# Layer 0's attention with its pieces in another order: maxima turned between two products, the keys' copy later, the second query eviction from memory on VectorE

**Trace summary.** One profiled execution on the slowest core, in us unless ns is written; L12 is line 12 of the kernel. 1 busy time (PEld: TensorE's weight loads), 2 busy tenths in 40 slices (PEclk: granted clock), 3 DMA queues, 4 the chain that ended last, 5 costly groups with the idle time before them and its releaser, 6 DMA issues.

```text
span 2277.1 us, 39221 instructions
## 1 busy us (share of the span) xinstructions
PE 2033.6 (89%) x14917; PEld 1256.3 (55%) x14922; DVE 1672.2 (73%) x2787; ACT 1239.7 (54%) x2916; POOL 666.2 (29%) x520
## 2 busy tenths in 40 slices
PE   7797888888876799999989999999999988799796
PEld 3454555556544444444456666666666656577643
DVE  5887576675878799956157777777778767676688
ACT  2456867868655466555533333333333366677585
POOL 0306768667665624000000000000000013244463
PEclk7898999998987899999999999999999999899997
DMA  4241000000000357454586666666666660000002
GB/s 125 62 114 52 2 1 2 1 1 3 20 20 1 103 215 263 198 222 177 197 244 193 204 192 196 205 190 197 205 188 198 204 207 1 1 1 1 1 1 74
DMA packets 134331, 255.34 MB, mean 112 GB/s; under 512 B 17868, under 2 KB 62785, under 8 KB 134017
## 3 DMA queue, kind: packets, MB, share of 16 engines
q1 hardware_dynamic: 113616, 185.05, 27.1%
q10 hardware_dynamic: 20529, 67.79, 7.5%
HBM read 169.28 MB, written 82.44 MB: 111 GB/s over the span
## 4 chain that ended last, share of the span: by engine, by line
PE 58%; DVE 23%; ACT 12%; issue 4%; DMA 2%; POOL 1%; SPq 1%; ACTq 0%; DVEq 0%; POOLq 0%
PE ps L483 55%; DVE arena L1005 8%; DVE arena L1014 7%; ACT arena L1956 5%; DVE arena L1008 4%; PE ps L491 3%; ACT arena L1705 3%; DVE arena L1021 2%; DVE arena L1011 1%; ACT arena L1964 1%; SPq L2151 1%; ACT arena L1806 1%; DMA arena<-share_scratch 1%; DMA arena<-in_Wk 1%; DVE arena L1024 0%
## 5 line engine op out<-in xcount | busy, mean ns | idle before, releaser
L483 PE MATMUL ps<-arena 128*128 128x512 f16 (+11 forms) x13703 | 1904.7, 297 | 128.6 <-ACT arena L1705 43.0
L483 PEld LDWEIGHTS ps<-arena 128*128 128x128 f16 (+6 forms) x13708 | 1113.6, 102 | 837.3 <-issue 114.9
L1005 DVE TENSOR_TENSOR arena<-arena 128x512 f32<-128x512 f32 (+6 forms) x991 | 721.8, 762 | 141.2 <-ACT arena L1914 92.4
L1705 ACT ACTIVATE arena<-ps,arena 128x512 f32<-128x512 f32 (+3 forms) x512 | 342.1, 686 | 196.9 <-PE ps L483 165.9
L1005 DVE TENSOR_TENSOR arena<-ps,arena 128x512 f16<-128x512 f32 (+9 forms) x440 | 238.1, 567 | 247.0 <-ACT arena L1709 105.7
L2021 POOL TENSOR_TENSOR arena<-arena 128x4 f32<-128x4 f32 (+3 forms) x50 | 84.2, 1684 | 1101.7 <-DVE arena L1008 1100.7
L1914 ACT CAST arena<-arena 128x512 f16<-128x512 f32 x256 | 158.2, 618 | 435.2 <-DVE arena L1005 429.9
L2060 POOL TENSOR_TENSOR arena<-arena 128x512 f16<-128x512 f32 (+1 forms) x288 | 345.9, 1222 | 99.6 <-ACT arena L1705 98.2
L1705 ACT ACTIVATE arena<-ps 128x512 f16<-128x512 f32 (+1 forms) x512 | 273.9, 605 | 72.8 <-PE ps L483 68.8
L491 PE MATMUL ps<-arena 128*128 128x128 f32 (+3 forms) x1214 | 197.8, 293 | 110.0 <-DVE arena L1014 36.4
L1011 DVE SCALAR_TENSOR_TENSOR arena<-ps,arena 128x512 f32<-128x512 f32 (+5 forms) x270 | 185.3, 689 | 116.2 <-PE ps L483 77.8
(11 more groups left out here) (82 smaller groups left out, 452.9 us busy)
## 6 DMA issues: line engine op xcount, KB each, us to landing
wide_scratch<-arena ACTq DMA_DIRECT2D x128, 512.0 KB, 2.6
arena<-share_scratch SPq DMA_DIRECT2D x512, 128.0 KB, 3.8
arena<-wide_scratch SPq DMA_DIRECT2D x128, 512.0 KB, 4.8
mq_scratch<-arena SPq DMA_DIRECT2D x16, 308.0 KB
vw_scratch<-arena SPq DMA_DIRECT2D x32, 154.0 KB
arena<-mq_scratch SPq DMA_DIRECT2D x16, 308.0 KB, 5.6
arena<-vw_scratch SPq DMA_DIRECT2D x8, 576.0 KB, 6.4
arena<-in_x SPq DMA_DIRECT2D x4, 1024.0 KB, 9.4
```

The costliest lines, as they stand in the source:

```text
L483: return e.matmul(o, l, r, start=start, stop=stop, skip_group_check=True)
L1005: return e.tensor_tensor(o, a, b, op)
L1705: return e.activation(o, i, f, bias=bias, scale=scale)
```

**Starting point.**

- median of 3 runs: 2281.51 us (2277.84 to 2286.36)
- the profiled execution: 2279.03 us
- its span, first to last instruction: 2277.1 us
- TensorE busy: 2033.6 us (89%)
- VectorE busy: 1672.2 us (73%)
- ScalarE busy: 1239.7 us (54%)
- GpSimd busy: 666.2 us (29%)
- mean granted TensorE clock: 0.944

**Computes.**

```
xn = layernorm(x);  q = xn @ Wq.T;  k, v = concat(ctx @ Wkv.T, xn @ Wlkv.T)      # 4 heads of 64
qn = rmsnorm(q) * 64**-0.5;  kn = rmsnorm(k)
attn = softmax(where(mask, qn @ kn.T, -big))                                     # 1024 queries, 77 + 1024 keys
x = x + tanh(g) * ((attn @ v) @ Wo.T + bo)
```

**Patch.** The pieces get other positions in `front`, `setup` and `routing`. The ScalarE copy of NR becomes a piece of its own, ND, 2.2 steps behind NR. QB(h) is turned between MX(h+1, 0) and MX(h+1, 1), into bank 1 for head 0 and bank 3 for the others. The ScalarE eviction of line 1807 is gone; VectorE copies the upper 64 partitions of QA to QB in memory instead, behind the operation that makes the low half, and a bank with queries is free after QA and the low half. Of the routing, the pieces of the first six half batches start 12 steps later and stand 5.8 steps apart instead of 6.5, and the sort starts 9 steps later with 1.35 steps between exchanges instead of 1.5.

```diff
+    def qb_bank(h):
+        return 3 if h else 1
+
     def front(b):
         o = []
-        for tg, (st, no, tu, pj, gap, rn, nr, tr) in enumerate(((-4, -1, 3, 7, 2.6, 16.8, (21, 22.5), (32, 34.8)),
-                                                               (0, 8, 17, 24, 2, 32, (37, 39), (40, 43)))):
-            o += [(st, "ST", b, tg), (no, "NO", b, tg), (tu, "TU", b, tg, 0), (tu + 1, "TU", b, tg, 1)]
+        for tg, (st, no, tu, pj, gap, rn, nr, tr, trg) in enumerate(((-4, -1, 6.6, 10, 2.5, 20, (23.5, 25), (32, 35.2), (0.8, 1.2)),
+                                                                    (0, 8, 20.2, 24, 2, 32, (37, 38.6), (40.6, 43.8), (0.8, 0.9)))):
+            o += [(st, "ST", b, tg), (no, "NO", b, tg), (tu, "TU", b, tg, 0), (tu + 0.7, "TU", b, tg, 1)]
...
             for w in range(2):
-                o += [(nr[w], "NR", b, tg, w)] + [(tr[w] + 0.7 * h, "TR", b, tg, 4 * w + h) for h in range(4)]
-        for h, (p, gap) in enumerate(((46, 1.2), (57, 1.2), (67.5, 1.25), (79, 1.35))):
-            o += [(p - 2, "KM", b, h)] + [(p + gap * m, "MX", b, h, m) for m in range(9)]
-            o += [(p + 8 * gap + 0.9, "NEG", b, h), (p + 8 * gap + 3, "QB", b, h)]
+                o += [(nr[w], "NR", b, tg, w), (nr[w] + 2.2, "ND", b, tg, w)]
+                o += [(tr[w] + trg[w] * h, "TR", b, tg, 4 * w + h) for h in range(4)]
+
+        for h, (first, second, gap, qb) in enumerate(((46, 47.1, 1.1, 57.4), (55.8, 58.8, 1.05, 68.8), (67.2, 70.2, 1.05, 80.2),
+                                                      (81.4, 82.65, 1.25, 94.6))):
+            o += [(first - 2, "KM", b, h), (first, "MX", b, h, 0)] + [(second + gap * m, "MX", b, h, m + 1) for m in range(8)]
+            o += [(second + 7 * gap + 0.8, "NEG", b, h), (qb, "QB", b, h)]
...
-        late = [(-35, "C5", 0), (-34.7, "C5", 1), (-34.3, "C5D", 0), (-34, "C5D", 1),
-                (-33.6, "C5", 2), (-33.3, "C5", 3), (-32.8, "C5D", 2), (-32.5, "C5D", 3)]
+        late = [(-32.8, "C5", 0), (-32.6, "C5", 1), (-32.4, "C5D", 0), (-32.2, "C5D", 1),
+                (-32, "C5", 2), (-31.8, "C5", 3), (-31.6, "C5D", 2), (-31.4, "C5D", 3)]
...
-            p = 216 + (2 + 6.5 * n if n < 6 else 54 if n == 6 else 90)
+            p = 216 + (14 + 5.8 * n if n < 6 else 54 if n == 6 else 90)
...
-        o += [(216 + 32, "SP", 0)]
+        o += [(216 + 41, "SP", 0)]
         ex = [(lv, k) for lv in range(10) for k in range(lv + 1)]
-        o += [(216 + 33.5 + 1.5 * n, "SX", 0) + x for n, x in enumerate(ex[:28])]
+        o += [(216 + 42.5 + 1.35 * n, "SX", 0) + x for n, x in enumerate(ex[:28])]
...
-            empty[bk] = [("qc" if w else "ka", 4 * g + h + 1), ("ql" if w else "kb", 4 * g + h + 1)]
+            empty[bk] = [("qa" if w else "ka", 4 * g + h + 1), ("ql" if w else "kb", 4 * g + h + 1)]
...
         def QBT(b, h):
-            bk = 1 + 2 * (h % 2)
+            bk = qb_bank(h)
...
                 stt(QA[64:128, h, c0:c0 + 512], bank(bk)[64:128], g2[64:128], QA[64:128, h, c0:c0 + 512], ALU.mult,
                     ALU.subtract).then_inc(S["ql"], 1)
+                cp(QB[0:64, h, c0:c0 + 512], QA[0:64, h, c0:c0 + 512]).then_inc(S["qc"], 1)
...
                 e.activation(QA[:, h, c0:c0 + 512], bank(bk), ACT.Copy, scale=g2).then_inc(S["qa"], 1)
-                e.activation(QB[0:64, h, c0:c0 + 512], bank(bk)[0:64], ACT.Copy, scale=g2[0:64]).then_inc(S["qc"], 1)
```

More of the change, by code:

```diff
@@ L1811, in QBT @@
             W.wait_ge("mt", 4 * b + h + 1)
-            e.copy(QB[64:65, h, :], bank(1 + 2 * (h % 2)).bitcast(F16)[64:65, :]).then_inc(S["qm"], 1)
+            e.copy(QB[64:65, h, :], bank(qb_bank(h)).bitcast(F16)[64:65, :]).then_inc(S["qm"], 1)
         def SCO(b, t):
@@ L1876, in SS @@
             e.copy(SC[:, 512 * q:512 * q + 512], bank((2, 3, 0, 1)[q])).then_inc(S["fb"], 1)
-        do = {"C2": C2, "C3S": C3S, "C5": C5, "PT": PT, "PU": PU, "PV": PV, "TU": TU, "EV": EV, "VH": VH, "NR": NR, "TR": TR, "QB": QBT, "SC": SCO,
+        do = {"C2": C2, "C3S": C3S, "C5": C5, "PT": PT, "PU": PU, "PV": PV, "TU": TU, "EV": EV, "VH": VH, "ND": NR, "TR": TR, "QB": QBT, "SC": SCO,
               "PA": PA, "RT": RT, "RC": RC, "SP": SPT, "W1": weight, "EP": EP, "SS": SS}
```

**Outcome.** The edit saved 0.8% of the run time.

The changed kernel takes 2265.56 us (median of 8 runs, 2255.37 to 2274.73) beside 2283.1 us for the kernel before (8 runs, 2277.84 to 2286.36) on the same chip: ratio 0.992, 95% interval 0.9897 to 0.9943. A second set gave 2266.41 beside 2283.86, ratio 0.9934 (0.9917 to 0.995). So the change wins 17.5 us: faster, as forecast, and inside the stated range, but less than half of the 38 us forecast. The profiled execution took 2256.28 us (span 2254.4, mean granted clock 0.952), 9 us under its own median; in the profiled pair the gain is 22.8 us.

The account below looks back on a forecast made before the run. The attention was taken as held by the order of work, no engine being full. Gains of 27 us (three periods), 3 (setup) and 8 (routing), 38 in all, gave 2243 us as median; 8-in-10 range 2222 to 2271.

Parts of the forecast that it names:

- Keys' copy later: Attention, keys' copy: ScalarE no longer waits, 12 us gained over three stalls; new TensorE waits at TR cost 4.
- Second query eviction: Attention, TR: moving it to VectorE gains 7 us over three periods; copies ahead of the first maxima cost 4.
- Maxima turned between two products: Attention, maxima: turning stalls shrink, 8 us gained, plus 3 from less time at half clock; together 11.
- TU, QB(2) and QB(3): Attention, later turnings: TU's stalls shrink, 5 us gained; QB(2) and QB(3) gain 3 and lose 3 in bank 3.
- Setup: Setup: the same ND and TR edits against similar stalls gain 3 us; C5's move gives nothing of its own.
- Routing: Routing: same work at other places, fewer pieces among the maxima, VectorE's idle time used; 8 of 183 us gained.
- rival 3: Routing: sort and normalising meet GpSimd's subtractions, VectorE operations get dearer; slower, up to 2290 us; chance 0.07.
- Rival 1: Whole kernel: the next wait is right behind, so half of the 38 us is won, 2262 us; chance 0.22.
- Rival 4: Attention: 24 copies at 1.2 us hold the maxima up, the periods' 27 us vanish, 2270 us; chance 0.13.
- A period over 140 us: Attention: sign that the forecast is wrong; it expected some 134 us between equal bursts, from 143.1.
- A new stall of over 2 us at TR or at MX(h+1, 1): Attention, TensorE: sign that the forecast is wrong; it had left 1.3 us at TR and 0.6 at MX(h+1, 1).
- signs of right: Attention: no L1796 wait, no stall over 2 us before first maxima, turnings under 1, period some 134, copies about 0.7.

Follow-up runs that it names:

- the second profile: The changed kernel timed and profiled once more, nothing changed: 2266.41 us, ratio 0.9934 to the kernel before.
- the fastest kernel: Changed kernel with the setup's old order and the first half's statistics and normalising earlier for batches 2 and 3: 2252.14 us, ratio 0.9868.

**Why the prediction came out as it did.**

The sign and the range held; the size did not, because the term for the maxima (11 us) was nearly all given back. The steps in their order:

*Keys' copy later (12 less 4).* The stall at ScalarE went, as said. The 4 left for the new wait was too small: 2.56 us a period, not 1.3. And what was won at the copy was not won in the sum: alone it gave 0.7 us, within the interval, and taking the rest of the wait away moved it by 2 us to the first maxima. I had argued that the stall "ends at one that was itself waiting"; the one behind it, VectorE's TR work, was not counted.

*Second query eviction (7 less 4).* Alone 4 to 5 us, near the net 3. The copy took 0.46 us, not 0.7, and 0.29 at the least where the lower bound was 0.15; but in the new order no time is lost without it: with TR spread, the move saves only 0.8 us of waits a period. Two edits were credited that remove much the same wait. The 4 for the first maxima's delay was wrong in kind: 1.57 us are there without a copy.

*Maxima turned between two products (11).* This is the step that failed. Its stalls went (3.17 to nothing, MX(h+1, 1) at 1.00 instead of the 0.6 left), but the term left only 0.6 us of new wait a turning and took it that VectorE, at 5.89 of 6 us, would let 1.5 us more through in each of two periods. It let nothing through: 4.5 us came back at once, and the 18 steps around the turning went from 32.2 to 31.8 us. VectorE had its maxima, two sets of statistics and the four normalising operations to do there, and these had lost their quiet place. The price was in the rows: the same form at 4.82 us beside GpSimd and 1.39 without. I used those rows for the routing and for the copy, and not for the NO that stands among head 2's maxima. With that half's statistics and normalising moved, the 18 steps take 25.2 us and the whole periods 135.7 and 134.0. What the higher price did of this and what the mere amount of work is open: no run changed the one without the other. The maxima alone, in the order before, lost 14.5 us where this term said 11 won.

*TU, QB(2) and QB(3) (5 + 3 − 3).* The time was not told apart. The stalls went as said: TU waits 0.52 us, QB(2) not at all and QB(3) 0.69, in the period of the earlier trace rows. In the working, 1.65 and 0.4 us three times are 6.2 and not 7, which changes the term by less than 1 us. The maxima moved alone lose 14.5 us, and one of their waits there (1.68 us) is for a VectorE operation other than a maximum, so TU's and PJ's moves may be a condition of the maxima's more than a gain of their own; no run tests that by itself.

*Setup (3).* The first landmark is 7.3 us early in the profiled pair, and at 207.2 with the setup's old order too, so that the lead is not the setup edits'; which edit won it is open. What the setup edits did is raise the median by 7 us, through the clock. The prediction had no such term, and put C5's move at nothing. C5 was undone only together with batch 0's pieces, so which of the two does it is open. By the mean clocks it is mainly this that parts the medians (17.5 us won) from the profiled pair (22.8, which is more than half of the forecast).

*Routing (8).* 13.2 alone and 12.6 beside the rest: the right mechanism, with VectorE's idle time used, at 1.6 times the size: landmark 22 to the last took 183.6 us instead of 196.7. The working has one misreading, without effect on the term: 1.33 us is one VectorE operation of the sort, and an exchange has two. Nothing of rival 3 showed.

*Rivals.* Rival 1 (2262) is what happened, in mechanism and within 4 us in size, though it was built as a flat half, and that the time is so near is in part luck: the two whole periods kept 6.7 us of 18, the routing all and more. Rival 4 is refuted: the copies took 0.46 us and not 1.2, and the wait that they were to make is there without them. The port rule of the Trainium skill (SBUF — State Buffer, "Who interferes with whom") was cited for the copies; the traces bear it out more at the normalising, 4.06 against 2.26 us for the same four instructions.

*The signs given.* A period over 140 us was the stated sign of wrong; it came to 139.0 and 139.5, by 0.5 us no alarm, and to 140.1 for the first in the second profile. "A new stall of over 2 us at TR or at MX(h+1, 1)" came true at TR (2.56), and among the maxima three products later than named, at MX(2, 4) (2.87). Of the signs of right, the turnings wait under 1 us (0.49, nothing, nothing and 0.69), while the period, the copy's price and the stall before the first maxima did not come as said.

Open: why some executions fall to the low clock in the setup and others with the same order and the same 2.3 us of idle time do not. The run with the maxima alone had a late first landmark as well (219.11) with the setup's order of before, but not by this: its clock from 120 to 144 us is 1.00, and where it is below the kernel before's is behind 170 us. That its clock is low there has another cause, then, which is open too.

**What to carry to other kernels.**

Where a stall is removed, read what every engine does in the next ten microseconds once it comes that much earlier: instructions that were cheap in the stall's quiet become dear beside the engine they now meet. Price every instruction of a form that has two prices in the trace, not only the ones that the diff touches. Judge a removed stall by two landmarks around it: here the stall of 3.17 us went and the stretch was 0.4 us shorter. And where two waits are removed on one chain, credit them once: here the first maxima took back what the keys' copy had given.

**What the runs showed of the hardware.**

- Four VectorE operations of 128x256 took 2.26 us with GpSimd at less work and 4.06 to 4.21 beside its subtractions; over 0 to 600 us the 32 of them took, before and after:

```profile
L1008 DVE TENSOR_SCALAR arena<-arena 128x256 f32<-128x256 f32 x32 | 14.7, 518 | 0.0
```

```profile
L1014 DVE TENSOR_SCALAR arena<-arena 128x256 f32<-128x256 f32 x32 | 19.4, 667 | 0.0
```

4.7 us more of VectorE with not one instruction added. In the fastest kernel they took 670 ns each, as in the changed one, so that what it wins is the place and not the price.

- A VectorE copy of 64x512 in 16 bits took 0.35 to 0.82 us in TR with a GpSimd operation running beside it, and 0.29 us between two of them (GpSimd's ended at 403.84 and the next began at 405.19):

```profile
387.21 0.82 DVE L1023 COPY arena<-arena 64x512 f16<-64x512 f16 x1
388.85 0.36 DVE L1023 COPY arena<-arena 64x512 f16<-64x512 f16 x1
403.90 0.29 DVE L1023 COPY arena<-arena 64x512 f16<-64x512 f16 x1
```

- TensorE's granted clock stayed at 0.50 (1.2 GHz) for 30 us, from 114 to 144 us, with TensorE busy 20.00 of 20 us in the middle of it, in one execution, and at 1.00 in another with the same order there. The first landmark came 14 us later for it. Of twelve executions of the changed kernel, the eight whose mean granted clock is 0.944 to 0.946 took 10 us longer in the mean than the four at 0.950 to 0.953. That these eight had the low stretch in the setup is inferred from the size of the difference, as only profiled executions show the clock by stretch.
